# A state scan's C row: four per-token sums against one channel-major multiply whose products TensorE transposes and adds up

## The chip, the core and the metric

The kernel runs on one core of a Trainium2 chip. Its engines are TensorE (PE in the profile), VectorE (DVE), ScalarE (ACT) and GpSimd (POOL); SyncE (SP) issues most of the DMAs. Each works through its own list in order, and semaphores tie the lists together. The metric is the time of one execution on the device in microseconds (us); less is better. All data is float32.

## What is computed

Two layers over x of shape (4, 1024, 128). The first has a selective state space mixer (inner width 256, 16 states) and a mixture of experts with 8 experts of width 352, two for each token, and one shared expert of width 192; the second has a polynomial attention and a mixture of experts of width 176. The change touches the mixer alone:

```
dt  = softplus(dbl[..., :64] @ W_dt + b_dt)
Bm  = dbl[..., 64:80];  Cm = dbl[..., 80:]           # dbl = xc @ W_x
dA  = exp(dt[..., None] * A);  dBx = (dt * xc)[..., None] * Bm[:, :, None, :]
h   = dA_t * h + dBx_t                               # for every token t
y   = einsum('bdn,bn->bd', h, C_t)                   # sum over the 16 states n
y   = (y + xc * D_param) * silu(z);  out = y @ W_out
```

## The kernel before

The mixer is cut into 8 chunks of 512 tokens (two for each of the four sequences), `q` in the code, and each chunk into 16 steps, one for each state `n`. Step `N = 16 q + n`, 128 in all, works on channels in partitions: two halves of 128 channels (`k`), 512 tokens along the free axis.

A step is: ScalarE writes the decay exp(dt A) of a half into PSUM (`pA`, L835); GpSimd multiplies dt x by the B row of the state, which a DMA has spread over all partitions (`dBx`, L648); VectorE scans each half over the tokens (`h`, L1162); TensorE turns the eight 128 x 128 blocks of h so that tokens are in partitions (`pH`, L746, "hflip"); VectorE adds them to `acc` with the C value of each token as a scalar, in four operations of 256 channels ("sum", L1183, L1181 in a chunk's first step). At a chunk's end TensorE turns `acc` back ("accT", L753), VectorE forms `y` (L1191, L1194), and TensorE multiplies by W_out ("mix_out"). In chunks with even `q` ScalarE also saves the last column of h (`carry`, L961), from which the odd chunk goes on (its scans carry the tile name `carry`).

The C values come from a projection of their own with tokens in partitions ("ct": 16 small matmuls L725, copy L922), which uses the shared PSUM bank `pM`, between the matmuls "dbl" (L718) and "dtr" (L733). The B rows go from `dbl` to DRAM and back, two states to a load (`bcb<-b_rows`, L845, issued by ScalarE), in two buffers.

Around the scans, `make_plan` lays out everything else, by the step: expert jobs (lane 0, and lane 1 for the second layer from step 56 on), each a pair of matmuls up ("up", L794, L795, L797), tanh (L976, L981) and gate (L1210, L1217), then a transposition and a matmul down ("flip", L808, L818), with ScalarE's copies `yj` (L988) and `hT` (L991) behind it; and the fronts (norm, routing, convolution, dt, combine), as `extras` at a step's end. The order inside a step is a list of words, `a scan b sum c hflip`: `a` is lane 0's job, `b` lane 1's, `c` a second job of lane 0, which every second step has below step 24 and every fourth from there on. All engines walk the same plan, so that what stands late in it on one engine holds everything behind it. What is reused is guarded by semaphores: `decay(N+1)` of a half waits for the scan of that half (`h_ready`), GpSimd's `dBx` is double buffered and waits for the scan two steps back, a scan waits for the hflip two steps back, an hflip for the sum of the step before it, and the first hflip of a chunk for `y` of the last one.

## Time and profile before

| | |
|---|---|
| time, 3 runs | 1298.37 us median (1295.57 to 1302.18) |
| span of the profiled execution | 1307.9 us |
| VectorE busy | 1017.0 us, 78% |
| TensorE busy | 929.5 us, 71% |
| GpSimd busy | 604.3 us, 46% (of it 303.4 in 128 dBx multiplies, 2373 ns each) |
| ScalarE busy | 577.0 us, 44% |
| steps | the first scan begins at 60.3 us, the last at 1093.9 us |

The profile is of one execution, and only its span is given; it is 9.5 us above the median of the runs. Busy time is the share in which an engine has an instruction running; matmul ends are modelled. A mean duration in a list counts each instruction from its start to its end, and neighbours overlap where nothing makes the second wait, so that four in a row take less than four times the mean; the busy time of the group has the overlap taken out.

### The profile page before, as it was taken

What the parts mean: (1) busy time and instruction counts of PE and PEld (TensorE: products, weight loads), DVE (VectorE), ACT (ScalarE), POOL (GpSimd) and SP (SyncE); (2) the same over time, 40 slices, a digit from 0 to 9 for tenths busy, and PEclk for the clock granted to TensorE, in tenths of its full rate; (3) what the DMA queues carried; (4) which work ended last, traced back from release to release, by engine and by line L of the source; (5) the groups of instructions that cost most, each with busy time, mean ns of one, the idle gap of its engine ahead of it and who ended that gap; (6) DMA issues with size and microseconds to landing.
All of it is one profiled execution on the core that took longest, in us unless ns stands there. A gap on an engine that the chain in (4) does not pass through costs nothing. (4 is left out here: it accounts for less than half of the span.)

```text
span 1307.9 us, 16996 instructions
## 1 busy us (share of the span) xinstructions
PE 929.5 (71%) x4484; PEld 657.1 (50%) x4484; DVE 1017.0 (78%) x2059; ACT 577.0 (44%) x1499; POOL 604.3 (46%) x416
## 2 busy tenths in 40 slices
PE   1467788776677869777887788776877887563680
PEld 0244465554455646554664565564645665432350
DVE  4398889899988998888979987889788998341333
ACT  1333545453446544644555554544464464221320
POOL 0238225675335434673255324864656363423405
PEclk9996789978888978988989998887987899675755
DMA  8812112133112212333222222343422332411404
GB/s 266 231 41 89 44 54 87 62 107 110 56 54 77 79 48 74 92 113 105 64 71 84 73 68 67 97 115 87 117 86 71 110 115 73 121 44 61 135 24 113
DMA packets 149770, 117.19 MB, mean 90 GB/s; under 512 B 15104, under 2 KB 137008, under 8 KB 149680
## 3 DMA queue, kind: packets, MB, share of 16 engines
q1 hardware_dynamic: 132272, 65.76, 17.8%
q10 hardware_dynamic: 9216, 33.56, 7.8%
q0 software_dynamic: 8192, 16.79, 4.0%
q8 instruction: 41, 0.67, 0.2%
q14 instruction: 49, 0.40, 0.1%
HBM read 76.74 MB, written 39.32 MB: 89 GB/s over the span
## 5 line engine op out<-in xcount | busy, mean ns | idle before, releaser
L648 POOL TENSOR_TENSOR dBx<-dtx,bcb 128x1024 f32<-128x1024 f32 x128 | 303.4, 2373 | 398.1 <-DVE h L1162 333.6
L1183 DVE SCALAR_TENSOR_TENSOR acc<-pH,ct,acc 128x256 f32<-128x256 f32 x480 | 197.3, 472 | 4.7 <-remote 3.3
L746 PE MATMUL pH<-const,h 128*128 128x128 f32 x1024 | 160.2, 303 | 43.9 <-DVE h L1162 15.1
L808 PE MATMUL pM<-const,hj 128*128 128x128 f32 (+3 forms) x588 | 125.3, 314 | 75.2 <-ACT hT L991 30.8
L620 POOL DMA_INDIRECT gy<-rows_out,slots x128 | 128.3, 1003 | 99.9 <-DMA rows_out<-yj 63.4
L607 POOL DMA_INDIRECT rows_in<-xn,slots x128 | 132.8, 1038 | 90.2 <-DVE expert L1108 58.3
L1162 DVE TENSOR_TENSOR_SCAN h<-pA,carry,dBx 128x512 f32<-128x512 f32 x128 | 157.0, 1268 | 19.9 <-ACT pA L835 13.6
L835 ACT ACTIVATE pA<-dt,am 128x512 f32<-128x512 f32 x256 | 167.3, 695 | 5.2 <-DVE h L1162 5.1
L1162 DVE TENSOR_TENSOR_SCAN h<-pA,dBx 128x512 f32<-128x512 f32 x128 | 149.2, 1207 | 20.9 <-ACT pA L835 12.0
L746 PEld LDWEIGHTS pH<-const,h 128*128 128x128 f32 x1024 | 126.8, 155 | 65.0 <-issue 27.8
L988 ACT ACTIVATE yj<-pM 128x128 f32<-128x128 f32 x248 | 69.3, 279 | 193.7 <-PE pM L818 170.7
L808 PEld LDWEIGHTS pM<-const,hj 128*128 128x128 f32 (+3 forms) x588 | 73.0, 148 | 152.1 <-issue 121.6
L794 PE MATMUL pG<-w13a,xgT 128*128 x184 | 88.1, 565 | 69.6 <-DVE hj L1217 65.9
L818 PE MATMUL pM<-w2b,hT 128*128 (+1 forms) x496 | 117.9, 341 | 7.1 <-ACT hT L991 4.9
L1210 DVE SCALAR_TENSOR_TENSOR hj<-tj,pG 128x352 f32<-128x352 f32 (+2 forms) x147 | 65.8, 448 | 68.0 <-ACT tj L981 41.4
L991 ACT ACTIVATE hT<-pM 128x256 f32<-128x256 f32 (+1 forms) x248 | 104.6, 422 | 0.5 <-PE pM L808 0.2
L818 PEld LDWEIGHTS pM<-w2b,hT 128*128 128x128 f32 x496 | 86.8, 218 | 33.8 <-issue 18.0
L818 PE MATMUL pM<-w2a,hT 128*128 x552 | 85.1, 295 | 0.0
L795 PE MATMUL pU<-w13a,xgT 128*128 x184 | 82.6, 535 | 0.0
L818 PEld LDWEIGHTS pM<-w2a,hT 128*128 128x128 f32 x552 | 78.5, 214 | 0.3
L794 PEld LDWEIGHTS pG<-w13a,xgT 128*128 128x128 f32 x184 | 32.4, 217 | 91.5 <-issue 91.1
L976 ACT ACTIVATE tj<-pG 128x352 f32<-128x352 f32 x92 | 42.8, 465 | 80.8 <-PE pG L794 68.1
(172 smaller groups left out, 1510.3 us busy)
## 6 DMA issues: line engine op xcount, KB each, us to landing
bcb<-b_rows ACTq DMA_DIRECT2D x64, 512.0 KB
rows_out<-yj SPq DMA_DIRECT2D x248, 64.0 KB
xg<-rows_in SPq DMA_DIRECT2D x184, 64.0 KB
rows_in<-gy SPq DMA_DIRECT2D x8, 512.0 KB, 5.6
mixed<-s_st SPq DMA_DIRECT2D x16, 256.0 KB
so<-rows_out SPq DMA_DIRECT2D x8, 512.0 KB
sr<-mixed SPq DMA_DIRECT2D x8, 512.0 KB
w13a<-in_L_ffn_w SPq DMA_DIRECT2D x2, 1408.0 KB, 8.1
```

Of the source, the lines that this page charges most:

```text
L607: pool.indirect_dma_start(rows_in[l][b % 2], bass.IndirectOffsetOnAxis(ap=slots[l][b][:, c, k:k + 1], axis=0), xn[:, c, :], None).then_inc ...
L620: pool.indirect_dma_start(gy[:, k, c, :], None, rows_out[l][b], bass.IndirectOffsetOnAxis(ap=slots[l][b][:, c, k:k + 1], axis=0)).then_inc ...
L648: pool.tensor_tensor(dBx[:, N % 2], dtx[q % 2][:], row, ALU.mult).then_inc(dBx_ready, 1)
L746: last = pe.transpose(pH[:, half, c * DI + k * P:c * DI + (k + 1) * P], h[:, N % 2, k, t * P:(t + 1) * P], ident)
L794: mm(pG[:, 0:hid], tok, w[:, 0:hid], start=True, stop=True).then_inc(gate_full, 1)
L795: mm(pU[:, 0:hid], tok, w[:, hid:2 * hid], start=True, stop=True).then_inc(gu_full[i], 1)
L808: last = pe.transpose(pM[0:w, m * P:(m + 1) * P], hj[i][:, k % 2, m * P:m * P + w], ident)
L818: last = mm(pM[:, YA:YA + P], hT[i][0:wd, m * P:(m + 1) * P], w[0:wd, m, :], start=(m == 0), stop=(m == len(ks) - 1))
L835: A(pA[:, k, :], dt[q % 2][:, k, :], ACT.Exp, scale=am[:, k, n:n + 1]).then_inc(decay_ready, 1)
L991: last = A(hT[i][:, 0:w], pM[:, 0:w], ACT.Copy)
L1162: dve.tensor_tensor_scan(h[:, N % 2, k, :], pA[:, k, :], dBx[:, N % 2, k, :], carry[:, k, n:n + 1] if q % 2 else 0.0, ALU.mult, ALU.add).t ...
L1183: last = dve.scalar_tensor_tensor(out=acc[:, t, :], in0=src, scalar=cn, in1=acc[:, t, :], op0=ALU.mult, op1=ALU.add)
```

## The change

The C row is handled like the B row. The matmul "dbl" makes all 96 rows (dt, B and C), "ct" is gone, and one load a step (`bc_load`) brings the state's B and C rows to all partitions, into one of three buffers. The scans write their result into `pA` in place of `h`. One VectorE multiply over both halves, 1024 elements, then makes `hc` = scanned state times the C row. TensorE turns `hc` with the same eight transposes as before, now as matmuls with the transposition flag that accumulate in `pH` over the 16 steps of a chunk. So the sums, `acc` and `ct` are gone. At a chunk's end ScalarE copies `pH` to `yT` (the memory of `y`), TensorE turns that back, and `y` follows. The decay of the next step now waits for `hc` and, after a carry copy, for that copy too; the copy moves ahead of the decays.

```
-WITH_SECOND = "a scan b sum c hflip".split()
-WITH_ONE = "a scan b sum hflip".split()
+WITH_SECOND = "a scan b c hflip".split()
+WITH_ONE = "a scan b hflip".split()
...
-        at(s + 6, "ct", q)
...
-            elif what == "sum" and 0 < step <= STEPS:
-                plan.append(("sum", step - 1))
-                if n == 0:
-                    plan.append(("accT", q - 1))
             elif what == "hflip":
                 if step and n == 0 and step <= STEPS:
+                    plan.append(("accT", q - 1))
                     plan.append(("y", q - 1))
... GpSimd, dBx
-                    if N % GB == 0:
-                        pool.wait_ge(b_loaded[G % 2], 16 * (G // 2 + 1))
+                    pool.wait_ge(bc_loaded[N % BCR], 16 * (N // BCR + 1))
...
-                    row = bcb[:, G % 2, N % GB:N % GB + 1, :].broadcast_to([P, DK, HALF])
+                    row = bcb[:, N % BCR, 0:1, :].broadcast_to([P, DK, HALF])
... TensorE, dbl
-                        last = mm(pM[0:R + NS, :], w_x[:, k, 0:R + NS], xc[q % 2][:, k, :], start=(k == 0), stop=(k == DK - 1))
+                        last = mm(pM[0:R + 2 * NS, :], w_x[:, k, :], xc[q % 2][:, k, :], start=(k == 0), stop=(k == DK - 1))
... TensorE, hflip
-                    pe.wait_ge(h_ready, 2 * (N + 1))
+                    pe.wait_ge(hc_ready, N + 1)
...
-                                last = pe.transpose(pH[:, half, c * DI + k * P:c * DI + (k + 1) * P], h[:, N % 2, k, t * P:(t + 1) * P], ident)
-                        last.then_inc(hflip_full, 1)
+                                last = mm(pH[:, half, c * DI + k * P:c * DI + (k + 1) * P], hc[:, N % 2, k, t * P:(t + 1) * P], ident,
+                                          is_transpose=True, start=(n == 0 and c == k == 0), stop=(n == NS - 1), skip_group_check=True)
+                    last.then_inc(hflip_full, 1)
... TensorE, accT
-                    pe.wait_ge(sum_done, 2 * NS * (q + 1))
+                    pe.wait_ge(acc_copied, q + 1)
...
-                            last = pe.transpose(pH[:, k, c * P:(c + 1) * P], acc[:, c, k * P:(k + 1) * P], ident)
+                            last = pe.transpose(pH[:, k, c * P:(c + 1) * P], yT[:, c, k * P:(k + 1) * P], ident)
... ScalarE, decay
+                if N:
+                    act.wait_ge(hc_ready, N)
+                    if (N - 1) // NS % 2 == 0:
+                        act.wait_ge(carried, (N - 1) // (2 * NS) * NS + (N - 1) % NS + 1)
                 for k in range(DK):
-                    if N:
-                        act.wait_ge(h_ready, 2 * (N - 1) + k + 1)
                     A(pA[:, k, :], dt[q % 2][:, k, :], ACT.Exp, scale=am[:, k, n:n + 1]).then_inc(decay_ready, 1)
... ScalarE, bc_load in place of b_group
+                if N >= BCR:
+                    act.wait_ge(dBx_ready, N - BCR + 1)
+                    act.wait_ge(hc_ready, N - BCR + 1)
+                src = bc_rows[q].rearrange("(w n) t -> n w t", w=2)[n:n + 1]
+                act.dma_start(bcb[:, N % BCR], src.broadcast_to([P, 2, HALF])).then_inc(bc_loaded[N % BCR], 16)
... ScalarE, at a chunk's end
+                elif kind == "accT":
+                    q, = a
+                    act.wait_ge(hflip_full, NS * (q + 1))
+                    act.wait_ge(zs_ready, q + 1)
+                    A(yT.rearrange("p c d -> p (c d)"), pH[:].rearrange("p h t -> p (h t)"), ACT.Copy).then_inc(acc_copied, 1)
... ScalarE, scan
+                    if q % 2 == 0:
+                        act.wait_ge(hc_ready, N + 1)
+                        A(carry[:, :, n], pA[:, :, HALF - 1], ACT.Copy).then_inc(carried, 1)
                     if N + 1 < STEPS:
                         decay(N + 1)
... VectorE, scan
-                        dve.tensor_tensor_scan(h[:, N % 2, k, :], pA[:, k, :], dBx[:, N % 2, k, :],
+                        dve.tensor_tensor_scan(pA[:, k, :], pA[:, k, :], dBx[:, N % 2, k, :],
...
+                    dve.wait_ge(h_ready, 2 * N + 2)
+                    if N >= 2:
+                        dve.wait_ge(hflip_full, N - 1)
+                    row = bcb[:, N % BCR, 1:2, :].broadcast_to([P, DK, HALF])
+                    dve.tensor_tensor(hc[:, N % 2], pA[:], row, ALU.mult).then_inc(hc_ready, 1)
```

VectorE's list around the boundary of step 48 (chunk 3 begins), before: the two scans (L1162), the four sums of step 47 (L1183), the gate of the second job (L1210, L1217), y, the next gate.

```order
L1162 SCALAR_TENSOR_TENSOR h<-pA,carry,dBx 128x512 x2
L1183 SCALAR_TENSOR_TENSOR acc<-pH,ct,acc 128x256 x4
L1210 SCALAR_TENSOR_TENSOR hj<-tj,pG 128x352
L1217 TENSOR_TENSOR hj<-hj,pU 128x352
L1191 SCALAR_TENSOR_TENSOR y<-xc,dpar,pH 128x512 x2
L1194 SCALAR_TENSOR_TENSOR y<-y,zs 128x1024
```

The same place of the changed kernel; its scans have line L1146, the multiply L1153, the gate L1178 and L1185, y L1159 and L1162.

```order
L1146 SCALAR_TENSOR_TENSOR pA<-pA,carry,dBx 128x512 x2
L1153 TENSOR_TENSOR hc<-pA,bcb 128x1024
L1178 SCALAR_TENSOR_TENSOR hj<-tj,pG 128x352
L1185 TENSOR_TENSOR hj<-hj,pU 128x352
L1159 SCALAR_TENSOR_TENSOR y<-xc,dpar,pH 128x512 x2
L1162 SCALAR_TENSOR_TENSOR y<-y,zs 128x1024
```

One row stands for four, and it is of this step, where the sums were of the step before.

ScalarE's list at the same boundary, before: the decays (L835), then the second job's tanh, tile copy, `yj` and `hT`, and the copy of the mixer's output (L897).

```order
L835 ACTIVATE pA<-dt,am 128x512 x2
L976 ACTIVATE tj<-pG 128x352
L969 ACTIVATE xgT<-pU 128x128
L988 ACTIVATE yj<-pM 128x128
L991 ACTIVATE hT<-pM 128x384
L897 ACTIVATE s_st<-pM 128x512
```

And of the changed kernel:

```order
L819 ACTIVATE pA<-dt,am 128x512 x2
L830 DMA bcb<-bc_rows 128x2x512
L962 ACTIVATE tj<-pG 128x352
L955 ACTIVATE xgT<-pU 128x128
L974 ACTIVATE yj<-pM 128x128
L977 ACTIVATE hT<-pM 128x384
L908 ACTIVATE y<-pH 128x1024
L882 ACTIVATE s_st<-pM 128x512
```

The copy of `pH` (L908) is new and stands behind the second job's copies; a load is issued in every step.

## Rows read from the trace of the kernel before

**Rows 1.** Busy time by stretch: stretch, length, busy us (x instructions), granted clock, DMA share, GB/s.

```profile
core 0: us, PE busy (x) PEld busy (x) DVE busy (x) ACT busy (x) POOL busy (x), PEclk, DMA share, GB/s
310.00:1110.00 800.00, 627.19 (x3230) 452.66 (x3229) 702.29 (x1410) 403.35 (x1068) 398.56 (x258) 0.89 0.28 83
```

**Rows 2.** Waits of VectorE, 60 to 1110 us: total us, times, longest.

```profile
DVE h L1162 <- ACT pA L835: 25.6, 26, 2.1
...
DVE h L1162 <- POOL dBx L648: 7.8, 3, 4.8
```

**Rows 3.** VectorE's groups by shape: busy us, mean ns, idle time before.

```profile
L1183 DVE SCALAR_TENSOR_TENSOR acc<-pH,ct,acc 128x256 f32<-128x256 f32 x480 | 197.3, 472 | 4.7 <-remote 3.3 <-PE pH L746 1.3
L1162 DVE TENSOR_TENSOR_SCAN h<-pA,carry,dBx 128x512 f32<-128x512 f32 x128 | 157.0, 1268 | 19.9 <-ACT pA L835 13.6 <-issue 3.2 <-POOL dBx L648 3.0
L1162 DVE TENSOR_TENSOR_SCAN h<-pA,dBx 128x512 f32<-128x512 f32 x128 | 149.2, 1207 | 20.9 <-ACT pA L835 12.0 <-POOL dBx L648 4.8 <-PE pH L746 3.4
L1217 DVE TENSOR_TENSOR hj<-hj,pU 128x352 f32<-128x352 f32 x92 | 47.9, 521 | 10.3 <-ACT xgT L969 5.4 <-remote 1.4 <-PE pU L795 0.8
...
L1217 DVE TENSOR_TENSOR hj<-hj,p 128x176 f32<-128x176 f32 x78 | 26.3, 337 | 2.7
```

**Rows 4.** Three lines of VectorE alone: duration ns min/median/max, first and last start.

```profile
L1132 DVE SCALAR_TENSOR_TENSOR xc<-v,ca x8: 1218/1500/3011, 33.8 to 917.8; 128x1024 f32<-128x1024 f32 x8
...
L1183 DVE SCALAR_TENSOR_TENSOR acc<-pH,ct,acc x480: 455/474/484, 75.1 to 1104.6; 128x256 f32<-128x256 f32 x160
...
L1217 DVE TENSOR_TENSOR hj<-hj,pU x115: 336/520/523, 139.2 to 1263.8; 128x352 f32<-128x352 f32 x92, 128x176 f32<-128x176 f32 x23
```

**Rows 5.** In order of time, step 48: start us, us, engine, [idle before].

```profile
441.70 2.45 DVE L1162 TENSOR_TENSOR_SCAN h<-pA,carry,dBx 128x512 f32<-128x512 f32 x2
...
444.07 1.63 DVE L1183 SCALAR_TENSOR_TENSOR acc<-pH,ct,acc 128x256 f32<-128x256 f32 x4
...
445.76 1.09 PE L753 MATMUL pH<-const,acc 128*128 128x128 f32 x8 [1.28 <-DVE acc L1183]
...
446.89 1.41 DVE L1191 SCALAR_TENSOR_TENSOR y<-xc,dpar,pH 128x512 f32<-128x512 f32 x2 [0.20 <-PE pH L753]
...
449.59 0.48 ACT L991 ACTIVATE hT<-pM 128x384 f32<-128x384 f32 x1
```

**Rows 6.** VectorE's groups by shape, two memsets of 1024 elements.

```profile
L1013 DVE MEMSET gy<- 128x1024 f32 x1 | 0.9, 912 | 1.0 <-PEq L1263 1.0
L1015 DVE MEMSET pA<- 128x1024 f32 x1 | 0.9, 912 | 0.2 <-issue 0.2
```

**Rows 7.** In order of time, step 43 and the next scan.

```profile
406.39 2.34 DVE L1162 TENSOR_TENSOR_SCAN h<-pA,dBx 128x512 f32<-128x512 f32 x2 [0.32 <-ACT pA L835]
...
409.35 1.31 ACT L835 ACTIVATE pA<-dt,am 128x512 f32<-128x512 f32 x2
...
411.18 1.22 DVE L1162 TENSOR_TENSOR_SCAN h<-pA,dBx 128x512 f32<-128x512 f32 x1
```

**Rows 8.** In order of time, scans of two neighbouring steps among the last.

```profile
1044.34 2.45 DVE L1162 TENSOR_TENSOR_SCAN h<-pA,carry,dBx 128x512 f32<-128x512 f32 x2
...
1049.49 2.45 DVE L1162 TENSOR_TENSOR_SCAN h<-pA,carry,dBx 128x512 f32<-128x512 f32 x2
```

**Rows 9.** In order of time, step 40: C projection, dt matmul, rank.

```profile
389.46 1.86 PE L725 MATMUL pM<-w_x,xc 128*128 128x16 f32 x16
...
391.72 1.54 PE L733 MATMUL pM<-dbl,w_dt 64*128 64x512 f32 x2 [0.40 <-ACT ct L922]
...
395.91 0.23 DVE L1092 TENSOR_TENSOR over<-rk,const 128x64 f32<-128x64 f32 x1 [4.45 <-ACT rk L866]
```

**Rows 10.** ScalarE's groups by shape, one of 1024 elements.

```profile
L933 ACT ACTIVATE ca<-v 128x1024 f32<-128x1024 f32 x8 | 8.5, 1060 | 0.3
```

**Rows 11.** In order of time, the boundaries of steps 80 and 96.

```profile
718.89 1.41 DVE L1191 SCALAR_TENSOR_TENSOR y<-xc,dpar,pH 128x512 f32<-128x512 f32 x2 [0.54 <-PE pH L753]
...
720.68 0.38 ACT L991 ACTIVATE hT<-pM 128x256 f32<-128x256 f32 x1
...
860.99 6.67 DVE L1194 SCALAR_TENSOR_TENSOR y<-y,zs 128x1024 f32<-128x1024 f32 x1
```

More of the change, by code:

```diff
@@ L261, in program @@
     for it in plan:
-        if it[0] in ("xT", "logits", "rank", "xs", "dbl", "ct", "dtr", "z", "mix_out", "gram", "pm", "wm", "attn"):
+        if it[0] in ("xT", "logits", "rank", "xs", "dbl", "dtr", "z", "mix_out", "gram", "pm", "wm", "attn"):
             takes(*it)
@@ L289, in program @@
     wide_before = [sum(2 * HID[j[0], j[2]] > 512 for j in lanes[0][:k]) for k in range(len(lanes[0]) + 1)]
-    carries = [sum((m // NS) % 2 == 0 for m in range(N + 1)) for N in range(STEPS)]
     with ExitStack() as ctx:
@@ L378, in program @@
         v = sb("v", [P, DK, HALF])
-        dbl = sb("dbl", [R + NS, HALF])
+        dbl = sb("dbl", [R + 2 * NS, HALF])
         zs = sb("zs", [P, DK, HALF])
@@ L403, in dram @@
             return nc.dram_tensor(name, shape, F32, kind="Internal").ap()
-        b_rows = [dram(f"b_rows{q}", (NS, HALF)) for q in range(CH)]
+        bc_rows = [dram(f"bc_rows{q}", (2 * NS, HALF)) for q in range(CH)]
         rows_in = [[dram(f"rows_in{l}{i}", (TILES * P, P)) for i in range(2)] for l in range(2)]
@@ L524, in _ @@
                     sp.wait_ge(bank_read, use["dbl", q])
-                    sp.dma_start(b_rows[q], dbl[R:R + NS, :]).then_inc(rows_stored, 16)
+                    sp.dma_start(bc_rows[q], dbl[R:R + 2 * NS, :]).then_inc(rows_stored, 16)
                 elif kind == "tile":
@@ L717, in _ @@
                     for k in range(DK):
-                        last = mm(pM[0:R + NS, :], w_x[:, k, 0:R + NS], xc[q % 2][:, k, :], start=(k == 0), stop=(k == DK - 1))
-                    last.then_inc(bank_full, 1)
-                elif kind == "ct":
-                    q, = a
-                    take("ct", q)
-                    for c in range(HT):
-                        for k in range(DK):
-                            last = mm(pM[:, c * NS:(c + 1) * NS], xc[q % 2][:, k, c * P:(c + 1) * P], w_x[:, k, R + NS:],
-                                      start=(k == 0), stop=(k == DK - 1))
+                        last = mm(pM[0:R + 2 * NS, :], w_x[:, k, :], xc[q % 2][:, k, :], start=(k == 0), stop=(k == DK - 1))
                     last.then_inc(bank_full, 1)
@@ L740, in _ @@
                     for half in range(2):
-                        if N:
-                            pe.wait_ge(sum_done, 2 * (N - 1) + half + 1)
                         for c in range(2):
@@ L947, in _ @@
                 elif kind == "decay":
-                    b_group(0)
-                    b_group(1)
+                    for N in range(BCR):
+                        bc_load(N)
                     act.wait_ge(prepared, 2)
```

70 lines of the change are left out of this document (17 added, 53 removed).

## Prediction, on record before the change was run

> **What bounds the kernel now.** The measured runs last 1298.37 us (median); the profiled execution has a span of 1307.9 us, 9.5 us more. I work out a difference against the span and put it on the median. Read first the table of busy time by stretch: between 310 and 1110 us VectorE is busy 702.29 of 800 us, the fullest engine, but with 12% of idle time [rows 1]. Read next what ended that idle time: decays that ScalarE wrote late are first, and the transposes of h, which the sums wait for, are not in the list's front at all [rows 2]. So the scanned part (60 to 1108 us) is two bounds in turn: VectorE's own list in plain steps, and a chain TensorE, ScalarE, VectorE where a step has two or three jobs. The 198 us after it hold no scan and I leave them alone. The third view is the list of shapes, which gives prices. The fourth is the order in time of single steps, and it decides how much of a cheaper step arrives at the end.
>
> **What VectorE saves in a step.** Out go four sums over 256 elements. Each row says 472 ns, but they overlap: 197.3 us for 480 is 0.41 us, so 1.64 us for four [rows 3]. In comes one multiply over 1024 elements, first input in PSUM, second and output in SBUF. Its nearest rows are the gate multiplies of the same kind: 521 ns for 352 elements, 337 ns for 176 [rows 3], so 1.045 ns an element, and 521 + 672 x 1.045 = 1223 ns. An SBUF-only row of 1024 elements has the same 1.22 us at its fastest (xc, 1218 ns [rows 4]); that is the lower end. The upper end is that line's maximum, 3.0 us. I take 1.22, since sums and gates never stretch: their maxima are 484 and 523 ns [rows 4]. The multiply waits for both scans to be complete, where the sums overlapped the scan's tail: 0.04 us of gap and 0.07 us of lost overlap, from scan at 441.70, 2.45 us long, and sum at 444.07 [rows 5]. Saving: 1.64 - 1.22 - 0.1 = 0.3 us, in good places 0.39; over 128 steps 40 to 50 us if VectorE alone set the end.
>
> The scans now write PSUM in place. No row shows a scan that does. A memset of 1024 elements costs 912 ns into PSUM and 912 ns into SBUF [rows 6], so I take no change; upper end 0.06 us a scan (the difference between the scan's two forms, 1268 and 1207 ns [rows 3], is the only spread it has), 15 us over 256 scans; a gain has no row that speaks for it, lower end 0.
>
> **Where the saving is lost: GpSimd.** GpSimd's dBx multiply (2.37 us in the table of busy time) starts when a scan pair ends. VectorE work that reads only SBUF stands still beside it: the xc multiply takes 1218 ns at best and 3011 ns at worst [rows 4], and what it takes too long is what it shares with a dBx multiply. Sums and gates, with one input in PSUM, run at full speed beside it. So in the some 40 steps in which convolution, xc, xn, dt or combine work follows the sums, that work resumes when dBx ends, whether 1.64 or 1.22 us came before: saving 0. The Trainium skill has this as a rule (SBUF — State Buffer, "Who interferes with whom"): VectorE and GpSimd share one port pair, an exclusive lock held for a whole instruction. By it the new multiply, with a single SBUF input, stays free of it too, as the rows of sums and gates have it; a reader who counts busy time alone would book 0.3 us here.
>
> **Plain steps.** The decay of the next step used to need only the scan; now the in-place buffer makes it wait for the new multiply. In the step at 406.39 us ScalarE began the decays at 409.35, while the scans were done at 408.73 [rows 7]: the decays stood behind ScalarE's other work anyway. After: multiply ends at 408.73 + 0.04 + 1.22 = 409.99; carry copy 0.20 (now ahead of the decays, and awaited) to 410.25; first decay 0.70 to 410.95; next scan 411.0. Before: 411.18. So an even chunk, which has the carry copy, gains 0.1 to 0.2 us, an odd one 0.25. Some 25 such steps: -3 us. Fourteen second-job steps without lane 1 pass the saving on, since their gate, tanh, gate chain starts at the sum's end: 14 x 0.35 = -5. Some 20 steps whose next work is immune to GpSimd: 20 x 0.25 = -5. Together -13.
>
> **Steps with lane 1.** Its gate stood right behind the scans and before the sums; now the multiply is ahead of it, so it and its TensorE job come 1.3 us later. In the last steps (period 5.15 us, from 1044.34 and 1049.49 [rows 8]) the loop over two steps is: multiply end and gate (4.4 us from the scan), TensorE's jobs of lane 1, hflip, lane 0 (4.4), ScalarE's hT and first decay (1.4), 10.2 us, or 5.1 a step. Gain 0 in 15 steps. In the eight second-job steps with lane 1, TensorE does lane 1 before the second job, and the tanh that the next gate needs comes 0.6 us later: +5.
>
> **The C projection leaves.** 16 small matmuls and ScalarE's copy go; C comes out of the wider dbl matmul, whose moving side keeps its 512 columns: 0. The matmuls start at 389.46, and the dt matmul, which shares the bank, starts at 391.72; VectorE then idles 4.45 us for the rank behind it [rows 9]. That is 2.26 us off a chain that is late by more. There are seven such places, one (125.30 us) with only 0.8 us of idle time: 6 x 2.3 + 0.8 = -15.
>
> **The chunk boundary.** Before: the sums were in SBUF, TensorE transposed them back at 445.76 in 1.09 us, y began at 446.89, with 0.20 us of wait [rows 5]. After: ScalarE must first copy 1024 elements from PSUM to SBUF, and in its order (above) that copy stands behind the second job's tanh and both of its copies; TensorE's transposes stand behind its flip; VectorE, in order, waits at y. At 441.70: the second job's hT copy ends at 450.07 [rows 5]; it starts some 0.3 us earlier without the sum; then copy 1.02 us (1060 ns is the row for 1024 elements from SBUF [rows 10]; a PSUM source starts a little sooner), transposes 1.09, three handovers of 0.1: y at 449.77 + 1.02 + 1.09 + 0.3 = 452.2 against 446.89, +5.3. Everything behind y, gate and next scan, moves with it, since TensorE's hflip waits for y as well. With lane 1, in the boundary of step 80: hT ends at 721.06, lane 1 adds what the old transposes give back, y at 723.5 against 718.89, +4.6 [rows 11]. At step 96 y's last operation took 6.67 us beside GpSimd [rows 11]; 5 us later GpSimd is done and it takes 1.2: +0.1. By the same reading: 16, 32, 48: 3 x 5.3; 64: +2.4; 80: +4.6; 96: +0.1; 112 and 128, without a second job: +2.6 and +1.9. Sum +28. Ends: 8 (if ScalarE's copy found a gap and only its 1.02 us counted) and 45 (if TensorE falls to the lower of its two levels, 1.2 in place of 2.4 GHz, behind the longer waits, and transposes and flips there take twice as long; the granted clock of the stretch is a mean 0.89 of full speed [rows 1]).
>
> **The B and C rows.** One load a step of 512 KB in place of one every two steps: 33.6 MB more, on a DMA share of 0.28 [rows 1]. The third buffer gives each load the lead that the odd steps had. VectorE waited only 7.8 us for dBx, in 3 waits [rows 2], so GpSimd has room for a later row. I take 0; ends -2 and +8.
>
> **Sum.** -13 + 5 - 15 + 28 + 0 = +5, and a little for GpSimd's loads, +1.6: span 1314.5, median 1305.
>
> **Rivals.**
> A. VectorE is the bound throughout: all 128 steps pay out 0.39 us (-50), the projection -15, the boundaries in full +28: -37, or 1262. For it: 702 of 800 us busy. Against it: the 12% idle, and the work that GpSimd stops.
> B. The boundary is mostly hidden, because ScalarE and TensorE work off what stands ahead of y and the next steps then run without waits: +8 in place of +28, 1285. For it: the decays of the next step are then long done, so that one of the waits for them [rows 2] goes. Against it: hflip waits for y, so the two engines stand still with VectorE.
> C. Slower: the decay behind the multiply. It decides from the point at which gates and other VectorE work between multiply and next scan take less than carry copy, its wait and the first decay (about 1.0 us). Gates of 352 take 1.0 us, of 192 or 176 only 0.7. If the two handovers cost 0.3 more than I took, some 80 steps lose 0.2 each (+16), and with PSUM-writing scans at 0.06 each (+15) the time is 1321 to 1336. For it: the wait for decays is already the first in VectorE's list, 25.6 us in 26 waits [rows 2]. Against it: those come where ScalarE is late for other reasons.
>
> **How the numbers follow.** This kernel's runs tell 0.5%, 6.5 us, from no change. Forecast 1305 (0.45, own range 1292 to 1316), A 0.13, B 0.2, C 0.22. Faster by over 0.5% (under 1291.9): A, three quarters of B and a little of the forecast, 0.3. Slower (over 1304.9): C and half of the forecast, 0.43. Within: 0.27. Range 1278 to 1324: it leaves out A and the far part of C.
>
> **What would show it.** The new multiply at 1.2 us, unstretched; scans still at 1.2 us a piece; VectorE's busy time down by 40 to 50 us and its idle time up by about as much; waits of y for the transposes of 2 to 7 us, eight times, where one of 0.20 stood [rows 5]; the step with the dt matmuls 2 us shorter; last steps still at 5.1 us. Waits for decays above 50 us would speak for C; y waits under 2 us for B. A multiply of 2 us or more, or a wait of GpSimd for rows in most steps, would break the sum in a way I have not priced.

## The result, and the profile after

The changed kernel takes 1320.42 us (median of 4 runs, 1316.13 to 1327.66) beside 1296.97 us for the kernel before in the same session: ratio 1.0184, 95% interval 1.014 to 1.0228. A second set of runs gave 1317.61 us, ratio 1.0155 (1.0111 to 1.0198). So the change costs 20 to 23 us. The forecast was 1305 with a range of 1278 to 1324; it is the slower side, near the upper end.

Busy time by stretch, as in [rows 1]:

```profile
core 0: us, PE busy (x) PEld busy (x) DVE busy (x) ACT busy (x) POOL busy (x), PEclk, DMA share, GB/s
310.00:1110.00 800.00, 603.40 (x3083) 437.35 (x3082) 672.56 (x1102) 407.69 (x1048) 406.44 (x260) 0.88 0.47 115
```

VectorE is less busy by 30 us in the same 800 us: it stands idle more. Its waits from 60 to 1140 us, as in [rows 2]:

```profile
DVE y L1159 <- PE pH L735: 54.2, 8, 8.7
DVE pA L1146 <- ACT pA L819: 36.5, 33, 3.1
DVE pA L1146 <- POOL dBx L639: 22.9, 6, 7.2
```

The first line is new in its size: `y` waits for the transposes that bring the sums back, in all eight boundaries. Waits for decays and for dBx have grown too. The groups, as in [rows 3] and [rows 4]:

```profile
L1146 DVE TENSOR_TENSOR_SCAN pA<-pA,carry,dBx 128x512 f32<-128x512 f32 x128 | 157.6, 1277 | 27.8 <-POOL dBx L639 15.7 <-ACT pA L819 11.5
L1153 DVE TENSOR_TENSOR hc<-pA,bcb 128x1024 f32<-128x1024 f32 x128 | 156.8, 1225 | 4.4
L1146 DVE TENSOR_TENSOR_SCAN pA<-pA,dBx 128x512 f32<-128x512 f32 x128 | 149.8, 1216 | 32.5 <-ACT pA L819 25.0 <-POOL dBx L639 7.2
```

The multiply takes 1225 ns and the in-place scans 9 ns more than before. In order of time, the boundary of step 48, which answers to [rows 5] (start, us, then the idle time before it in brackets):

```profile
454.04 2.46 DVE L1146 TENSOR_TENSOR_SCAN pA<-pA,carry,dBx 128x512 f32<-128x512 f32 x2
...
461.59 1.49 PE L800 MATMUL pM<-w2a,hT 128*128 x6
...
463.29 0.48 ACT L977 ACTIVATE hT<-pM 128x384 f32<-128x384 f32 x1
463.66 1.03 ACT L908 ACTIVATE y<-pH 128x1024 f32<-128x1024 f32 x1
...
464.74 1.09 PE L735 MATMUL pH<-const,y 128*128 128x128 f32 x8 [1.67 <-ACT y L908]
465.87 1.41 DVE L1159 SCALAR_TENSOR_TENSOR y<-xc,dpar,pH 128x512 f32<-128x512 f32 x2 [7.13 <-PE pH L735]
```

This is the chain of the forecast: the second job's `hT`, then the copy, then the transposes, then `y`. It starts 11.83 us behind the scan, before 5.19: +6.6 where I had +5.3.

**Where the time went.** The start of each scan pair can be read in the order of time. The interval from one to the next is a step's period, and a step can be one of four kinds: 7 boundaries; 16 steps that are number 8 or 9 of their chunk (in the first seven chunks the next chunk's dt projection runs there, and `ct` stood there; in the last chunk it doesn't); 17 second-job steps; 87 others. Both kernels were profiled twice. Changed minus before, in us:

| kind | first pair of profiles | second pair | forecast |
|---|---|---|---|
| boundaries, steps 16 to 112 | +32.2 | +28.0 | +26 (and 1.9 at 128) |
| steps 8 and 9 of a chunk, 16 steps | -22.8 | -23.7 | -15 |
| second-job steps, 17 | +4.7 | +5.5 | 0 |
| others, 87 | +7.5 | +6.1 | -8 |
| first to last scan | +21.7 | +15.8 | +3 |
| behind the last scan | -10.2 | +5.8 | 0 |

Of the others' 6.1, 5.1 lie in the seven steps just behind a boundary. The last line of the first pair was an accident: that execution of the kernel before spent 214.0 us behind its last scan, the second one 198.0 (span 1294.2), the changed kernel 203.8 twice. The 5.8 us of the second pair hold the eighth boundary, which the forecast had at 1.9: `y` of the last chunk starts 12.99 us behind the last scan (at 1096.17) before, and 16.15 us behind it (at 1112.54) in the changed kernel.

```profile
1109.16 1.41 DVE L1191 SCALAR_TENSOR_TENSOR y<-xc,dpar,pH 128x512 f32<-128x512 f32 x2 [1.78 <-PE pH L753]
1128.69 1.41 DVE L1159 SCALAR_TENSOR_TENSOR y<-xc,dpar,pH 128x512 f32<-128x512 f32 x2 [5.86 <-PE pH L735]
```

### The profile page after: what moved, and what is told of

The parts are those of the page before. It is cut to its first block and busy times, and to the rows that moved or that the text cites. A ratio compares the mean times of both kernels' runs of the same rounds, so it can differ in the third digit from the quotient of the medians.

```text
span 1321.8 us, 16301 instructions
## 1 busy us (share of the span) xinstructions
PE 914.4 (69%) x4356; PEld 650.2 (49%) x4356; DVE 989.9 (75%) x1675; ACT 590.4 (45%) x1499; POOL 606.2 (46%) x416
## 3 DMA queue, kind: packets, MB, share of 16 engines
q10 hardware_dynamic: 34816, 67.12, 22.9%
## 5 line engine op out<-in xcount | busy, mean ns | idle before, releaser
L727 PE MATMUL pH<-const,hc 128*128 128x128 f32 x1024 | 164.1, 312 | 73.1 <-DVE hc L1153 52.3
L727 PEld LDWEIGHTS pH<-const,hc 128*128 128x128 f32 x1024 | 133.9, 161 | 92.7 <-DVE hc L1153 60.4
L1146 DVE TENSOR_TENSOR_SCAN pA<-pA,carry,dBx 128x512 f32<-128x512 f32 x128 | 157.6, 1277 | 27.8 <-POOL dBx L639 15.7
L819 ACT ACTIVATE pA<-dt,am 128x512 f32<-128x512 f32 x256 | 166.7, 687 | 24.9 <-DVE hc L1153 18.5
L1146 DVE TENSOR_TENSOR_SCAN pA<-pA,dBx 128x512 f32<-128x512 f32 x128 | 149.8, 1216 | 32.5 <-ACT pA L819 25.0
L600 POOL DMA_INDIRECT rows_in<-xn,slots x128 | 135.5, 1058 | 74.6 <-DVE expert L1094 42.7
L1153 DVE TENSOR_TENSOR hc<-pA,bcb 128x1024 f32<-128x1024 f32 x128 | 156.8, 1225 | 4.4
L776 PE MATMUL pG<-w13a,xgT 128*128 x184 | 85.3, 549 | 70.2 <-DVE hj L1185 69.2
L1178 DVE SCALAR_TENSOR_TENSOR hj<-tj,pG 128x352 f32<-128x352 f32 (+2 forms) x147 | 66.0, 449 | 68.0 <-ACT tj L967 44.5
L779 PE MATMUL p<-w13b,xgT 128*128 x114 | 54.8, 566 | 30.9 <-DVE hj L1185 30.0
```

What stands on the lines that cost most here:

```text
L600: pool.indirect_dma_start(rows_in[l][b % 2], bass.IndirectOffsetOnAxis(ap=slots[l][b][:, c, k:k + 1], axis=0), xn[:, c, :], None).then_inc ...
L727: last = mm(pH[:, half, c * DI + k * P:c * DI + (k + 1) * P], hc[:, N % 2, k, t * P:(t + 1) * P], ident, is_transpose=True, start=(n == 0 ...
L776: mm(pG[:, 0:hid], tok, w[:, 0:hid], start=True, stop=True).then_inc(gate_full, 1)
L819: A(pA[:, k, :], dt[q % 2][:, k, :], ACT.Exp, scale=am[:, k, n:n + 1]).then_inc(decay_ready, 1)
L1146: dve.tensor_tensor_scan(pA[:, k, :], pA[:, k, :], dBx[:, N % 2, k, :], carry[:, k, n:n + 1] if q % 2 else 0.0, ALU.mult, ALU.add).then_in ...
L1153: dve.tensor_tensor(hc[:, N % 2], pA[:], row, ALU.mult).then_inc(hc_ready, 1)
```

## The experiments

All ratios are to the kernel before, with 95% intervals. "Changed" is the changed kernel's second set of runs, 1317.61 us. The runs were made in four groups, in which the kernel before took 1295.1 to 1299.3 us; a difference of two medians from different groups is uncertain by up to 4 us on that account. A profile is of one execution. By kind of step, a run is compared with the second profile of the changed kernel.

**The changed kernel again.** 

> The changed kernel as it is, beside the kernel before on the same chip, so that the runs below have a firm footing. By the first measurement the ratio is 1.018, 23 us; the profiled executions differ by 14 us only, because the profiled execution of before was some 10 us slow behind its last scan. If that is so, a ratio of 1.014 to 1.023 comes back here. If instead the profiles were right and the medians were off, it comes back at about 1.010.

Measured: 1317.61 us, 1.0155 (1.0111 to 1.0198): inside the first range, and the medians, not the first profiles, had the right difference.

**The kernel before again.** 

> The kernel before, unchanged, for a second profiled execution. The first took 1309.7 us, 12 us over its median, with the last scan at 1093.9 us and 214 us behind it, where the changed kernel takes 204 us. If that tail was an accident of the one execution, the last scan is again at about 1092 to 1095 us and the span about 1296 us. If the slow part lies in the steps, the last scan comes at about 1083 us and the changed kernel's loss to the last scan is 33 us instead of 24.

Measured: 1295.99 us, last scan at 1096.2 us, span 1294.2. The tail was the accident.

**The turn back early.** 

> Only the place of the turn back (ScalarE's two copies of the sums and TensorE's eight transposes) in the first step of a chunk is moved: planned ahead of that step's scan, so that it stands ahead of the decays, the expert pair and lane 1's job on ScalarE and TensorE. Theory: the y multiply waits for it 48 us in 7 boundaries, and the scans of the seven boundary steps come 32 us later than before; with the turn back ahead, the wait falls to about 15 us and 20 to 30 us come back (ratio to before about 1.00). Rival: the wait moves to the expert jobs that now stand behind the copies and transposes on ScalarE and TensorE (2 to 3 us a boundary), and only 5 to 10 us come back.

```
             for what in order:
+                if what == "scan" and step and n == 0 and step <= STEPS:
+                    plan.append(("accT", q - 1))
...
-                    plan.append(("accT", q - 1))
                     plan.append(("y", q - 1))
```

(One copy of the sums stands there, L908, not two.) Measured: 1284.18 us, 0.9902 (0.9864 to 0.994): 33 us less than changed, and faster than before. The same boundary in its order of time:

```profile
440.01 2.46 DVE L1147 TENSOR_TENSOR_SCAN pA<-pA,carry,dBx 128x512 f32<-128x512 f32 x2
...
443.37 1.03 ACT L909 ACTIVATE y<-pH 128x1024 f32<-128x1024 f32 x1
...
444.27 1.31 ACT L820 ACTIVATE pA<-dt,am 128x512 f32<-128x512 f32 x2
444.45 1.09 PE L736 MATMUL pH<-const,y 128*128 128x128 f32 x8 [1.67 <-ACT y L909]
...
445.58 1.41 DVE L1160 SCALAR_TENSOR_TENSOR y<-xc,dpar,pH 128x512 f32<-128x512 f32 x2 [0.87 <-PE pH L736]
...
447.00 0.83 PE L801 MATMUL pM<-w2a,hT 128*128 x6
```

and its waits from 60 to 1140 us, where the changed kernel had 48.3 us in 7 for `y` from 60 to 1125:

```profile
DVE y L1160 <- PE pH L736: 12.8, 5, 3.5
```

`y` starts 5.57 us behind the scan. The decays begin 4.26 us behind the scan (3.75 in the changed kernel: 457.79 and 454.04), and no wait for them is new. By kind of step: boundaries -29.2, the steps behind them -5.4, everything else +7.9, together -26.7 from the first to the last scan; behind the last scan it is 3.4 us less (200.4 for 203.8), and `y` starts 12.72 us behind that scan. The rival (5 to 10 us) falls. The forecast's term was an order in the plan, not a property of the accumulating transposes.

**Rows side by side.** 

> The B and C rows of a state stand side by side in DRAM, so that a load writes one piece of 4 KB to a partition instead of two of 2 KB; bytes, order and waits are as in the changed kernel. The changed kernel's queue has 34816 packets, 22.9% of the 16 DMA engines' span for 67.12 MB, before 9216 packets, 7.8% for 33.56 MB. Theory: the queue's share falls to about 16%, the landing from 5.3 to about 4 us, GpSimd's and VectorE's waits for late rows shrink, and 2 to 6 us come back. Rival: the rows are early enough anyway, and the time stays within 2 us.

```
-                    sp.dma_start(bc_rows[q], dbl[R:R + 2 * NS, :]).then_inc(rows_stored, 16)
+                    for w in range(2):
+                        sp.dma_start(bc_rows[q].rearrange("(n w) t -> w n t", w=2)[w], dbl[R + w * NS:R + (w + 1) * NS, :]).then_inc(rows_stored, 16)
...
-                src = bc_rows[q].rearrange("(w n) t -> n w t", w=2)[n:n + 1]
+                src = bc_rows[q].rearrange("(n w) t -> n w t", w=2)[n:n + 1]
```

The two stores make the wait for them 32 a chunk in place of 16. Measured: 1311.84 us, 1.0121 (1.0079 to 1.0163), 6 us less than changed, which the two intervals don't separate by themselves (the run with both edits, below, does). The queue of the row loads (packets, MB, share of the 16 engines), in the changed kernel and here, each with the load's median landing:

```profile
q10 hardware_dynamic: 34816, 67.12, 22.9%
bcb<-bc_rows ACTq DMA_DIRECT2D x128, 512.0 KB, 5.3
```

```profile
q10 hardware_dynamic: 18432, 67.12, 16.1%
bcb<-bc_rows ACTq DMA_DIRECT2D x128, 512.0 KB, 3.8
```

The same bytes in half as many packets take 30% less queue time. In the profile the second-job steps gain most (-4.7). How a late row costs VectorE shows in step 18. In the changed kernel:

```profile
218.86 2.35 POOL L639 TENSOR_TENSOR dBx<-dtx,bcb 128x1024 f32<-128x1024 f32 x1 [4.58 <-DMA bcb<-bc_rows]
219.07 2.17 DVE L1081 TENSOR_TENSOR_SCAN incl<-const,nt 128x8 f32<-128x8 f32 x1
```

and here:

```profile
218.12 2.36 POOL L640 TENSOR_TENSOR dBx<-dtx,bcb 128x1024 f32<-128x1024 f32 x1 [2.86 <-DMA bcb<-bc_rows]
...
219.54 1.02 DVE L1079 TENSOR_TENSOR over<-rk,const 128x64 f32<-128x64 f32 x1
...
220.85 0.17 DVE L1082 TENSOR_TENSOR_SCAN incl<-const,nt 128x8 f32<-128x8 f32 x1
```

A late row need not make VectorE wait for dBx; here it pushes dBx under VectorE's own SBUF-only work. A routing scan of eight elements, 0.17 us by itself, lasts until dBx ends (218.86 + 2.35 = 221.21). No view of waits books that.

It can be added up. The stretch of a VectorE instruction is what it takes over the shortest time that the same instruction has in any of the profiles; I sum those over 0.1 us in the 104 plain and second-job steps. The kernel before has 52.5 us (47.3 in its first profile), changed 66.2 (64.2), this run 62.4, and the next one, with half the bytes, 57.7. The number of dBx multiplies that start within 0.4 us of the end of a scan pair goes the same way: 74 of 126 before, 45 changed, 60 here, 66 in the next run. So 14 to 17 us of stretch are new, and earlier rows take back 4 and 8.5 of them. One line of it is the convolution, before and changed (second profiles, 60 to 1110 us; busy us, mean ns):

```profile
L1122 DVE SCALAR_TENSOR_TENSOR ca<-xs,cw,ca 128x512 f32<-128x512 f32 x42 | 39.6, 944 | 1.0
L1108 DVE SCALAR_TENSOR_TENSOR ca<-xs,cw,ca 128x512 f32<-128x512 f32 x42 | 43.7, 1040 | 1.0
```

**One row instead of two.** 

> The changed kernel, but each load brings the B row alone (2 KB to a partition, 256 KB a step, half the bytes and half the packets), and the multiply takes that row in place of the C row, so the result is left wrong in that. Order and waits are unchanged. Theory: interleaving the rows brought 5.8 us by a landing of 3.8 instead of 5.2 us; with half the bytes as well, the landing falls to about 3 us, and the kernel comes to 1306 to 1313 us, so the loads cost the changed kernel 5 to 12 us of its 20. Rival: the loads' bytes make all the waits for dBx (20 us more than before), and the kernel comes to 1300 us or less.

```
-                src = bc_rows[q].rearrange("(w n) t -> n w t", w=2)[n:n + 1]
-                act.dma_start(bcb[:, N % BCR], src.broadcast_to([P, 2, HALF])).then_inc(bc_loaded[N % BCR], 16)
+                src = bc_rows[q].rearrange("(w n) t -> n w t", w=2)[n:n + 1, 0:1]
+                act.dma_start(bcb[:, N % BCR, 0:1], src.broadcast_to([P, 1, HALF])).then_inc(bc_loaded[N % BCR], 16)
...
-                    row = bcb[:, N % BCR, 1:2, :].broadcast_to([P, DK, HALF])
+                    row = bcb[:, N % BCR, 0:1, :].broadcast_to([P, DK, HALF])
```

The kernel leaves the C row out, so its sums are those of another function. Measured: 1308.97 us, 1.0065 (1.004 to 1.0089), 9 us less than changed. Landing 3.4 us, queue share 9.1%. The size is as expected, and the rival (1300 or less) falls. The place is not settled: in the one profiled execution the second-job steps gave -7.1, but the first-to-last-scan time was unchanged (+0.1), and 4.8 us came behind the last scan.

**Both edits.** 

> Both edits that gave time back: the turn back planned ahead of the scan, and B and C rows side by side in DRAM. If they are independent, -33 and -6 us add up to 1278 us, ratio 0.985 to the kernel before. If the interleaved rows only shortened waits at the boundaries that the early turn back has removed, it stays at 1284 us.

Measured: 1268.84 us (1267.93 to 1270.06), 0.9767 (0.974 to 0.9794): 30 us faster than the kernel before in its session and 49 less than changed. Against the early turn back alone (0.9902) the interleaved rows bring 15 us, and here the intervals stand clear of each other. By kind against changed: boundaries -29.2, steps 8 and 9 +0.8, second-job -4.1, others -8.4, total -40.9; the rest is behind the last scan (194.4 us for 203.8). That is 10 us more than the two gains measured apart by the medians and 13 by the ratios, at the edge of what the four intervals together allow (some 10 us); whether the edits help each other stays open.

**The projection back.** 

> The changed kernel with the token-major C projection put back where it was (16 matmuls into the shared bank, ScalarE's copy, between the dbl and the dtr projection); nothing reads its result. Theory: the traces put the gain of its going at 23 us over the eight pairs of steps 8-9 to 104-105 (I had forecast 15), because it stood in the chain over the shared bank on which dtr, softplus and dt wait; then this kernel is 15 to 23 us slower than the changed one (1333 to 1341 us). Rival: those steps gained from VectorE's lighter work, as all steps should, and the projection alone is worth 5 us or less.

```
+        at(s + 6, "ct", q)
...
+                        for k in range(DK):
+                            last = mm(pM[:, c * NS:(c + 1) * NS], xc[q % 2][:, k, c * P:(c + 1) * P], w_x[:, k, R + NS:],
+                                      start=(k == 0), stop=(k == DK - 1))
...
+                    A(ct[:, q % 2, :, :].rearrange("p c n -> p (c n)"), pM[:, 0:HT * NS], ACT.Copy).then_inc(bank_read, 1)
```

Measured: 1340.92 us, 1.0308 (1.0273 to 1.0343): 23 us more than changed. The 16 steps 8 and 9 take 22.2 us more, all others 7.0 together. In its order of time, the place of [rows 9]:

```profile
403.56 1.96 PE L718 MATMUL pM<-w_x,xc 128*128 128x16 f32 x16
405.56 0.22 ACT L917 ACTIVATE ct<-pM 128x64 f32<-128x64 f32 x1 [2.05 <-PE pM L718]
...
409.06 0.22 DVE L1092 TENSOR_TENSOR over<-rk,const 128x64 f32<-128x64 f32 x1 [2.70 <-ACT rk L861]
```

In the changed kernel the same `over` waits 0.42 us (before: 4.45):

```profile
406.03 1.07 DVE L1078 TENSOR_TENSOR over<-rk,const 128x64 f32<-128x64 f32 x1 [0.42 <-ACT rk L851]
```

Counted from the scan of its step (41), `over` starts 4.02 us behind in the changed kernel (402.01) and 6.30 us here (402.76): 2.28 us, just what the forecast read off [rows 9]. But the periods of steps 25, 57, 73 and 89 grow by 4.0 to 5.2 us. The place in step 25 shows why: TensorE's granted clock. In the changed kernel, then here:

```profile
270.00:273.60 3.60, 3.51 (x21) 2.48 (x21) 2.68 (x4) 2.37 (x6) 2.37 (x1) 1.00 0.03 11
```

```profile
272.00:275.00 3.00, 2.60 (x3) 1.00 (x4) 1.22 (x1) 0.68 (x2) 2.34 (x1) 0.56 0.00 0
275.00:279.00 4.00, 4.00 (x17) 3.36 (x16) 0.71 (x2) 1.58 (x5) 0.00 (x0) 0.50 0.00 0
```

Behind the 16 small matmuls (270.04, 1.96 us) and the 0.41 us in which TensorE waits for the copy, the clock falls to its lower level, 1.2 GHz: the two dt matmuls take 2.04 us for 1.09, the six down matmuls 1.49 for 0.83, the eight transposes 1.74 for 1.09. The step is 4.6 us longer, about half of it the order of the work and half these slower matmuls. Steps 57, 73 and 89 are alike: over each of the four the granted clock is 1.00 in the changed kernel, 0.65 to 0.74 on the mean with the projection, and 0.65 to 0.85 in the kernel before. That is why the projection is worth 3 us a chunk on the mean, and not the forecast's 2.26.

**The multiply by halves.** 

> The multiply is cut in two: scan of half 0, its multiply, scan of half 1, its multiply, and ScalarE's carry copy and decay of a half wait for that half alone. My theory on the steps that are no boundary (they lost 12 us where I had forecast a gain of 8): the decays now start only behind the whole multiply, so that scan, multiply, carry copy and decay form a ring of about 5.3 us a step; then VectorE's waits for a decay fall from 36.5 us to under 12, and the last scan comes 8 to 20 us earlier, although VectorE gets about 128 x 0.1 us more to do for the second start. First rival, the rows' traffic and GpSimd's collisions made the 12 us: then nothing is gained and the kernel is 5 to 13 us slower than the changed kernel. Second rival, the boundaries are all there is: within 5 us.

```
                         dve.tensor_tensor_scan(pA[:, k, :], pA[:, k, :], dBx[:, N % 2, k, :],
                                                carry[:, k, n:n + 1] if q % 2 else 0.0, ALU.mult, ALU.add).then_inc(h_ready, 1)
+                        dve.wait_ge(h_ready, 2 * N + k + 1)
...
+                        dve.tensor_tensor(hc[:, N % 2, k, :], pA[:, k, :], bcb[:, N % BCR, 1, :], ALU.mult).then_inc(hc_ready, 1)
```

Measured: 1345.2 us, 1.0369 (1.0325 to 1.0413): 28 us more than changed; none of the three predicted that. Waits for decays did fall, from 36.5 us (34.2 in the second profile) to 24.3 us in 20. But look at one of the last steps, here and in the changed kernel:

```profile
1067.51 1.28 DVE L1144 TENSOR_TENSOR_SCAN pA<-pA,carry,dBx 128x512 f32<-128x512 f32 x1
1068.83 0.69 DVE L1149 TENSOR_TENSOR hc<-pA,bcb 128x512 f32<-128x512 f32 x1
1069.44 1.28 DVE L1144 TENSOR_TENSOR_SCAN pA<-pA,carry,dBx 128x512 f32<-128x512 f32 x1
1070.76 0.69 DVE L1149 TENSOR_TENSOR hc<-pA,bcb 128x512 f32<-128x512 f32 x1
...
1072.60 1.28 DVE L1144 TENSOR_TENSOR_SCAN pA<-pA,carry,dBx 128x512 f32<-128x512 f32 x1
```

```profile
1062.16 2.47 DVE L1146 TENSOR_TENSOR_SCAN pA<-pA,carry,dBx 128x512 f32<-128x512 f32 x2
1064.66 1.22 DVE L1153 TENSOR_TENSOR hc<-pA,bcb 128x1024 f32<-128x1024 f32 x1
...
1067.14 2.47 DVE L1146 TENSOR_TENSOR_SCAN pA<-pA,carry,dBx 128x512 f32<-128x512 f32 x2
```

5.09 us here, 4.98 there (4.88 at its best, in the second profile). A multiply starts 0.04 us behind the end of the scan it needs; an operation that needs nothing from its neighbour starts 0.08 us before that one's end. Two halves pay 0.12 twice, and 1.38 us in place of 1.22. I had counted 0.1 us a step for the second start. In steps 113 to 124, which have little other VectorE work, the period is 5.17 us on the mean for 5.09, so this is not where the 31.4 us over the 127 periods arise. In the 104 plain and second-job steps VectorE is busy 36.5 us more (758.1 for 721.6), and idle 11.4 less. Of the 36.5, 17 are the multiplies' own 0.16 us a step, and 18.5 are stretch (84.7 for 66.2 us; the convolution's mean goes from 1040 to 1170 ns). The likely reason, argued from the order and not tested: only one half of the multiply, 0.69 us, still stands between the end of the scan pair and VectorE's SBUF-only work, where 1.22 us stood, so dBx covers more of that work.

**The decay twice, in both kernels.** 

> The changed kernel, but ScalarE computes the decay of half 0 twice in each step (same values, 0.7 us more before the scans may start). It doubles the suspected cost: in the changed kernel a decay may start only behind the multiply, in the kernel before it could start behind the scan of its half. Ring theory: the decays end just when VectorE needs them (34 us in 32 waits), so most of the 0.75 us shows in each of the steps without much other VectorE work; 30 to 60 us more than the changed kernel (1348 to 1378 us). Rival: ScalarE has room (45% busy) and the waits for decays stand at steps that wait for something else anyway; then under 10 us more.

> The same doubled decay of half 0 in the kernel before, as the control of the run above. Ring theory: there the decay of half 0 starts 1.2 us before the scan of half 1 ends and has the sum's 1.6 us as well, so 0.75 us more is mostly covered: 0 to 20 us slower than before, and clearly less than the changed kernel loses. Rival: both lose the same within 8 us, and the later start of the decays is not what ate the multiply's gain.

```
                 for k in range(DK):
+                    if k == 0:
+                        A(pA[:, k, :], dt[q % 2][:, k, :], ACT.Exp, scale=am[:, k, n:n + 1]).then_inc(twice, 1)
+                        act.wait_ge(twice, N + 1)
```

Measured: 1343.64 us, 1.0387 (1.0351 to 1.0422), 26 us more than changed; in the kernel before 1320.14 us, 1.0193 (1.0174 to 1.0211), 25 us more. The waits for decays from 60 to 1110 us, changed (34.2 us without the edit) and before (20.9 in the second profile):

```profile
DVE pA L1149 <- ACT pA L822: 61.6, 50, 2.9
```

```profile
DVE h L1165 <- ACT pA L838: 46.4, 32, 3.9
```

The waits grow by 27 and 26 us, and the times by as much. The ring theory needed a clear difference; it falls as the reason why the change pays nothing in plain steps. What stands is its weaker half: in both kernels a decay that is 0.7 us later costs some 0.2 us a step. These two runs say how sensitive the kernels are to a late decay, not what the later start in the changed kernel costs. That start does show in the waits: 34.2 us for 20.9 before, and 24.3 and 22.5 us (60 to 1140 us) in the two runs where a decay need not wait for the whole multiply, by halves and from SBUF. Both put other work on VectorE, so what the 13 us are worth in time is not shown.

**The gate ahead of the multiply.** 

> The version with the early turn back and the interleaved rows (1269 us), and from step 56 on lane 1's two gate operations stand between the scans and the multiply on VectorE. Theory from the half multiply (28 us slower, where 20 us more of multiplies stood in the profile): an operation that needs the result of the one just ahead of it loses the 0.08 to 0.1 us by which independent ones overlap; with the gate between, 70 steps gain 0.1 us each, and the kernel comes to 1262 us. Ring theory: the decays start 0.65 us later in 70 steps and stand there longer than VectorE has other work, so the kernel is slower, 1280 to 1310 us.

```
-WITH_SECOND = "a scan b c hflip".split()
-WITH_ONE = "a scan b hflip".split()
+WITH_SECOND = "a scan b mul c hflip".split()
+WITH_ONE = "a scan b mul hflip".split()
```

Measured: 1267.44 us (1259.76 to 1275.15), 0.9782 (0.9745 to 0.9818): no difference from 1268.84 that can be told. The ring theory's 1280 to 1310 falls once more, and my 1262 isn't shown either.

**The multiply from SBUF.** 

> The changed kernel, but the scans write h to SBUF (into hc) and the multiply works on it in place, with two SBUF inputs; the decays wait for the scan of their half alone, as in the kernel before, and the carry copy of 2 columns stands on VectorE ahead of the multiply. Theory of the port pair, from my forecast's term on the multiply: dBx starts at the scan's end, just as the multiply does, and one holds up the other; where xc with two SBUF inputs has a mean of 2.1 us in the changed kernel, the multiply goes from 1.22 to about 2 us on the mean, or dBx as much later: 60 to 110 us slower than the changed kernel (1378 to 1428 us). Rival, the decays' earlier start wins and the collisions stay few: within 10 us of the changed kernel or faster.

```
-                        dve.tensor_tensor_scan(pA[:, k, :], pA[:, k, :], dBx[:, N % 2, k, :],
+                        dve.tensor_tensor_scan(hc[:, N % 2, k, :], pA[:, k, :], dBx[:, N % 2, k, :],
...
-                    dve.tensor_tensor(hc[:, N % 2], pA[:], row, ALU.mult).then_inc(hc_ready, 1)
+                    dve.tensor_tensor(hc[:, N % 2], hc[:, N % 2], row, ALU.mult).then_inc(hc_ready, 1)
```

Measured: 1399.74 us, 1.0788 (1.0755 to 1.0821): 82 us more than changed. The multiply and its partner in the list of groups, and the multiply's durations (min/median/max):

```profile
L1151 DVE TENSOR_TENSOR hc<-hc,bcb 128x1024 f32<-128x1024 f32 x128 | 228.5, 1785 | 4.4
L1151 DVE TENSOR_TENSOR hc<-hc,bcb x128: 1224/1226/4083, 62.6 to 1202.8; 128x1024 f32<-128x1024 f32 x128
L639 POOL TENSOR_TENSOR dBx<-dtx,bcb 128x1024 f32<-128x1024 f32 x128 | 331.1, 2588 | 448.0 <-DVE hc L1143 255.3 <-DMA bcb<-bc_rows 192.1
```

Half of the multiplies still take 1.23 us; those that meet dBx take up to 4.08, and dBx gains 0.21 on the mean. The multiplies are busy 72 us more than in the changed kernel (228.5 for 156.8); the 64 carry copies, which this run also puts on VectorE, are another 19.9 us. That the scan writes PSUM, so that the multiply has one SBUF input, keeps those 72 us off VectorE, over three times what the change lost.

A version with a tile of its own for h, the scans' output, was planned first, with the same theory (1390 to 1450 us). It has no time: the tile leaves 32 B of a partition's SBUF free where the next one needs 1536.

## Why the prediction was right, and which steps of it failed

Its range held and its direction was right (slower by over 0.5%, 0.43); its middle was 13 to 15 us too low, and the time lies just outside the 1292 to 1316 that the forecast gave itself. The boundaries, which decide the sign, came near the forecast one by one. That the rest ended so near is in part luck: the plain and second-job steps were 20 us worse than forecast, and the projection 8 us better. The sum also has +1.6 us for the loads, for which it names no row.

- **The multiply: 1.22 us, unstretched. Right.** 1225 ns, and 1223 to 1227 ns in the lists of durations, beside GpSimd too. The reason (one input in PSUM) is shown by the multiply from SBUF. The Trainium skill's rule (SBUF — State Buffer, "Who interferes with whom") says the same: a VectorE instruction with at most one SBUF input, outside the two-port modes, doesn't contend with GpSimd, and one with two does, if GpSimd reads SBUF. The traces agree on both: 1223 to 1227 ns with one, up to 4083 ns with two. Saving in a bound step: steps 113 to 124 take 62.15 us before and 61.12 after, 0.09 us each, near the 0 that the forecast gave such steps and far from 0.3.
- **The scan onto its own input: no change. Right,** 9 ns a scan, 2.3 us in all, within the ends.
- **The boundary: +28. Right in place and size, short by its wake.** The seven between the scans had 25.6 of it and measured +28.0 and +32.2; one by one 5.3, 5.3, 5.3, 2.4, 4.6, 0.1, 2.6 were forecast and 6.6, 5.5, 6.2, 1.0, 4.4, 0.0, 4.3 came (second pair). The eighth has `y` 3.2 us later for 1.9. The steps behind take 5.1 more, which had no term. What I had left at the far end of the range is TensorE's clock. In the changed kernel, around step 48:

```profile
452.00:457.00 5.00, 3.58 (x22) 2.68 (x22) 4.90 (x6) 2.60 (x7) 4.18 (x2) 1.00 0.39 107
458.00:463.00 5.00, 4.12 (x14) 3.08 (x14) 0.71 (x2) 1.84 (x4) 2.35 (x1) 0.66 0.55 137
...
468.00:473.00 5.00, 4.32 (x21) 4.35 (x22) 4.93 (x6) 0.00 (x0) 0.95 (x1) 0.50 0.00 0
```

```profile
458.88 0.89 PE L776 MATMUL pG<-w13a,xgT 128*128 x2 [2.07 <-DVE hj L1185]
```

  TensorE went into this stretch after 2.07 us idle, the granted clock fell from 1.00 to 0.66 within it, and the six down matmuls took 1.49 us instead of 0.83; after the wait for `y` it is 0.50 (1.2 GHz). From this job's first matmul to the end of `hT` it takes 4.89 us here, 3.24 before and 3.15 with the turn back early: 1.6 us, enough for the 1.3 between +5.3 and +6.6. With the turn back early the clock stays at 1.00 from 443 to 458 us, the down matmuls take 0.83 us and the wake is gone.
- **The C projection: -15. Right in kind, mis-sized:** -23. The 2.26 us of order were right (2.28 where the projection is put back, in step 41). What had no price is TensorE's clock: in four of the seven chunks the step with the small matmuls is 4.0 to 5.2 us longer with them, and the granted clock falls from 1.00 to 0.65 to 0.74.
- **"I take 0" for the rows: failed.** Half the bytes give 9 us back (1.0065 for 1.0155); interleaving gives 6 alone and 15 on top of the early turn back. I had asked if GpSimd would make VectorE wait, from 7.8 us in 3 waits; the second profile of the same kernel has 16.1 us in 5, so that row was a thin base, and the changed kernel has 18.3 and 22.2 (60 to 1110 us). The larger price is that the later dBx lies under SBUF-only work, the very mechanism that I used one part earlier. The upper end, +8, was nearer than 0.
- **Plain and second-job steps: -13 + 5. Failed:** +11.6, of it 5.1 behind boundaries and 5.5 in second-job steps, where interleaved rows gave 4.7 back; the remainder is about +1, not -8. In these 104 steps (second pair) VectorE's busy time fell by 16 us (737.7 to 721.6): 30 off its own work, 14 on by stretch. Its idle time rose by 28 (64.9 to 92.5), of it 15 us of waits for decays, 6 for dBx and 4 for tanh. With both edits it is 83.0 idle, the stretch 63.5, and these steps are 1 us shorter than before. So 7 us of the plain steps' gain stay missing even then, with 11 us more stretch and 11 us more waits for decays than before to account for them; how they share it no run shows. The forecast's sign of VectorE's busy time down by 40 to 50 us missed for the same reason: it fell by 27 and 30, since a stretched instruction counts as busy.
- **Rivals.** A (VectorE throughout, 1262) had the boundaries in full; it fell by the plain steps, which paid nothing where it has 0.39 us in each. B (boundary hidden, 1285) fell. The early turn back comes to its number, 1284, but not by its road: the boundaries are then 1 us shorter than before, where B has +8. C (decay behind the multiply, 1321 to 1336) has a part of the truth: waits for decays grew by 11 and 13 us, to 36.5 and 34.2 where over 50 would have spoken for it, and the scans cost 9 ns and not 60.
- **Open:** 2.6 of the 5.8 us behind the last scan, beside the eighth boundary's 3.2; what the later decays cost in time; and the 10 us by which both edits together exceed their two gains.

## What to carry to other kernels

When a sum moves from SBUF into an accumulator that another engine must empty, price the emptying by what stands ahead of it in that engine's order, and place it there before you judge the idea: here the order alone made the difference between 1.6% slower and 1% faster, and with the rows side by side 2.3% faster. A small operation on a shared bank costs what it holds up in the chain, and on TensorE it can cost the clock of the matmuls behind it too, in four of seven places here about as much again as its own time. A transfer with slack can still cost, if the work that it releases then falls beside work that it stretches; compare durations, not only waits.

## What the runs showed of the hardware that I had not expected

- A scan that writes the PSUM tile that it reads costs 9 ns of 1.2 us (1216 against 1207, 1277 against 1268; back at 1207 and 1268 where it writes SBUF, in the multiply from SBUF).
- Two 2 KB pieces to a partition cost the DMA engines 42% more than one of 4 KB (22.9 against 16.1% of the span for 67.12 MB), and 1.5 us of landing (5.3 against 3.8).
- The hold-up by a GpSimd multiply is not in proportion to VectorE's work: an eight-element scan went from 0.17 to 2.17 us.
- On VectorE, an operation behind one that it needs starts 0.04 us after its end, an independent one 0.08 us before: 0.12 us for each dependence.
- A few small matmuls can cost TensorE its clock: with the projection put back it is granted 1.00 from 268 to 272 us, 0.56 from 272 to 275 and 0.50 to 279, where without them it stays at 1.00.
